# Half of the softmax exponentials in one batch, and a layer of eight groups as straight code

**Trace summary.** One profiled execution on the slowest core, in us unless ns is written; L12 is line 12 of the kernel. 1 busy time (PEld: TensorE's weight loads), 2 busy tenths in 40 slices (PEclk: granted clock), 3 DMA queues, 4 the chain that ended last, 5 costly groups with the idle time before them and its releaser, 6 DMA issues.

```text
span 4107.8 us, 143562 instructions
## 1 busy us (share of the span) xinstructions
PE 3771.3 (92%) x51008; PEld 3054.4 (74%) x51008; DVE 3131.0 (76%) x4905; ACT 3240.6 (79%) x8954; POOL 2568.1 (63%) x3259
## 2 busy tenths in 40 slices
PE   5999699996899999999899998999989999899995
PEld 5888688884677777777777776777767777677774
DVE  7999544444788878878788887888878888788883
ACT  4888577774788878888788887888878888788883
POOL 3333332323777777767777777777777777777771
PEclk9999899998999999999999999999999999999998
DMA  2000000000112111111112111121111211111111
GB/s 84 0 0 0 5 0 0 0 0 21 30 34 58 39 29 43 48 41 36 31 43 54 35 36 32 39 58 31 35 39 37 54 36 34 41 32 39 37 33 41
DMA packets 128483, 131.86 MB, mean 32 GB/s; under 512 B 72001, under 2 KB 81474, under 8 KB 127170
## 3 DMA queue, kind: packets, MB, share of 16 engines
q1 hardware_dynamic: 128066, 126.27, 12.7%
HBM read 23.46 MB, written 2.10 MB: 6 GB/s over the span
## 4 chain that ended last, share of the span: by engine, by line
PE 49%; issue 16%; DVE 10%; POOL 10%; ACT 5%; SPq 5%; DMA 4%; POOLq 1%; DVEq 0%; ACTq 0%
PE bank L1396 6%; PE bank L1663 5%; DVE tu L1207 5%; PE bank L1398 4%; PE bank L1397 4%; PE bank L1647 4%; PE bank L1624 4%; PE bank L1465 4%; POOL rsb L596 3%; PE bank L1443 3%; SPq L463 3%; PE bank L1477 2%; POOL P L634 2%; PE bank L1674 2%; DMA QP<-PTs 2%
## 5 line engine op out<-in xcount | busy, mean ns | idle before, releaser
L596 POOL TENSOR_TENSOR rsb<-tu 128x512 f32<-128x512 f32 x768 | 1013.4, 1323 | 174.0 <-DVE tu L1207 135.4
L1207 DVE TENSOR_TENSOR tu<-bank,tabs 128x1024 f32<-128x1024 f32 x768 | 918.6, 1220 | 201.6 <-POOL rsb L596 76.1
L914 ACT ACTIVATE P<-bank,nb,rn 128x64 f32<-128x64 f32 x3072 | 959.0, 452 | 31.5 <-POOL nb L618 28.7
L558 POOL TENSOR_TENSOR P<-P,ri 128x512 f32<-128x512 f32 x256 | 266.1, 1039 | 590.2 <-DVE ri L1114 590.2
L1396 PE MATMUL bank<-W_high,yTh 128*128 128x512 f32 x1152 | 534.7, 464 | 85.3 <-DVE tu L1207 50.0
L634 POOL TENSOR_TENSOR P<-P,ri 128x1024 f32<-128x1024 f32 x192 | 367.5, 1914 | 292.8 <-DVE ri L1242 288.5
L1624 PE MATMUL bank<-ident,rsb 128*128 128x128 f32 x3072 | 463.0, 281 | 5.6 <-issue 2.7
L1398 PE MATMUL bank<-W_high,yTl 128*128 128x512 f32 x1152 | 460.4, 400 | 0.0
L1397 PE MATMUL bank<-W_low,yTh 128*128 128x512 f32 x1152 | 459.6, 399 | 0.0
L1624 PEld LDWEIGHTS bank<-ident,rsb 128*128 128x128 f32 x3072 | 355.3, 142 | 109.5 <-issue 57.2
L627 POOL TENSOR_TENSOR rsb<-rsb,rn 128x512 f32<-128x512 f32 x384 | 400.9, 1049 | 26.0 <-issue 22.1
(11 more groups left out here) (136 smaller groups left out, 8562.4 us busy)
## 6 DMA issues: line engine op xcount, KB each, us to landing
QP<-PTs SPq DMA_DIRECT2D x672, 64.0 KB, 2.0
V<-PTs SPq DMA_DIRECT2D x672, 64.0 KB, 2.0
W<-attn_w_dram SPq DMA_DIRECT2D x5, 1536.0 KB, 7.3
xs<-XB SPq DMA_DIRECT2D x48, 128.0 KB
xs<-XB SPq DMA_DIRECT2D x48, 127.0 KB
W<-attn_w_dram SPq DMA_DIRECT2D x5, 512.0 KB, 3.7
F<-up_w_dram SPq DMA_DIRECT2D x6, 384.0 KB, 7.1
XA<-x_dram SPq DMA_DIRECT2D x4, 512.0 KB, 6.1
```

Of the source, the lines that this page charges most:

```text
L596: pool.tensor_tensor(r, t[:, 0], t[:, 1, :, ::-1, :], ALU.add).then_inc(C.rsum.sem, 1)
L914: e = act.activation(pv[:, h], SPS[r][:, c * 2 * WIN:(c + 1) * 2 * WIN].rearrange("t (b k) -> t b k", b=2), ACT.Exp, bias=nb[:, r * 8 + c: ...
L1207: dve.tensor_tensor(t, ps, tb, ALU.mult).then_inc(C.rotated.sem, 1)
```

**Starting point.**

| | us |
| --- | --- |
| median of 3 runs | 4115.17 (4109.91 to 4122.7) |
| the profiled execution, time | 4109.6 |
| the profiled execution, span | 4107.8 |
| TensorE busy | 3771.3 (92% of the span) |
| ScalarE busy | 3240.6 (79%) |
| VectorE busy | 3131.0 (76%) |
| GpSimd busy | 2568.1 (63%) |
| chain that ended last: TensorE, and issue | 49%, 16% |

**Computes.**

```python
def attn_layer(x, Wqkv, qs, ksc, Wo):
    ...
    q = l2norm(q) * qs
    k = l2norm(k) * ksc
    ...
    q = q * cos * scale + rotate_half(q) * sin * scale
    k = k * cos * inv + rotate_half(k) * sin * inv
    out = local_attention(q, k, v)          # softmax over a window of 64 keys, 16 heads of 64
    return out.transpose(0, 2, 1, 3).reshape(b, n, INNER) @ Wo

def ffn_layer(x, g, bln, W1, b1, W2, b2):
    ...
    a, gate = jnp.split(xn @ W1 + b1, 2, -1)
    return a * jax.nn.gelu(gate, approximate=False) @ W2 + b2

for i in range(DEPTH):                      # 6
    x = attn_layer(shift_tokens(x), Wqkv[i], q_scale[i], k_scale[i], Wo[i]) + x
    x = ffn_layer(shift_tokens(x), ln_g[i], ln_b[i], W1[i], b1[i], W2[i], b2[i]) + x
```

**Patch.** Heads 0 to 7 keep one exponential each, read from the scores' bank. For heads 8 to 15 GpSimd now makes the Q part unit length as it does with K, VectorE adds the negated row maximum to the scores and writes them to the probabilities' tile, and ScalarE takes the exponential of all eight heads in one instruction. All eight groups of a layer are straight code inside the loop over the layers; the next layer's weights are loaded after the third group. The split of the feed-forward weights becomes a step of its own in the third group. The order of turns is new on every engine.

```diff
             def refill_up(self, operation, g):
+                if self.kind == "layer" and self.g == g:
+                    operation(self.layer)
...
-            def steady(layer, before, kind):
-                with nc.Fori(0, NFB - ENTRY, engines=[eng.engine], hint_back_edge=True) as j:
-                    turns(Group(layer, before, j + ENTRY, kind))
...
             def later(layer, before):
-                for g in range(ENTRY):
+                for g in range(NFB):
                     turns(Group(layer, before, g, "layer"))
-                if between:
-                    between(layer)
-                steady(layer, before, "loop")
-
-            with eng.Fori(0, LAYERS - 2 if between else LAYERS - 1) as i:
+                    if between and g == 2:
+                        between(layer)
+
+            with nc.Fori(0, LAYERS - 2 if between else LAYERS - 1, engines=[eng.engine], hint_back_edge=True) as i:
                 later(i + 1, i)
...
# SyncE
             def turns(t):
+                t.unit(spread, -4)
                 t.block(shift_state, -2)
                 t.unit(spread, -3)
                 t.unit(spread, -2)
                 t.unit(spread, -1)
-                t.unit(spread, 0)
                 t.refill(load_wo)
...
# GpSimd
-                    q = rn[:, p * 2 * H:p * 2 * H + 16].rearrange("t (c r) -> t r c", r=2)[:, r]
-                    pool.tensor_tensor(nb[:, r * 8:r * 8 + 8], mx[:, r * 8:r * 8 + 8], q, ALU.mult)\
+                    q = rn[:, p * 2 * H:p * 2 * H + 8].rearrange("t (c r) -> t r c", r=2)[:, r]
+                    pool.tensor_tensor(nb[:, r * 8:r * 8 + 4], mx[:, r * 8:r * 8 + 4], q, ALU.mult)\
...
+                    t.unit(unit_length, -2, 1)
...
# ScalarE
+                    act.wait_ge(C.below.sem, C.below.of(n, r + 1))
...
-                    for c in range(8):
+                    for c in range(4):
...
+                def exps_rest(w):
+                    n, p = w.n, w.p
+                    act.wait_ge(C.below.sem, C.below.of(n, 2))
+                    pv = PL[p].rearrange("t (b k) -> t b k", b=2)[:, :, 8 * WIN:16 * WIN]
+                    act.activation(pv, pv, ACT.Exp).then_inc(C.prob.sem, 1)
...
# VectorE
+                def below(w, r):
+                    n, p = w.n, w.p
+                    dve.wait_ge(C.rowmax.sem, C.rowmax.of(n, r + 1))
+                    pv = PL[p].rearrange("t (b c r k) -> t c r b k", b=2, c=8, r=2)[:, 4:8, r]
+                    dve.tensor_tensor(pv, SPS[r][:, BANK // 2:BANK].rearrange("t (c b k) -> t c b k", c=4, b=2),
+                                      mx[:, r * 8 + 4:(r + 1) * 8].unsqueeze(2).unsqueeze(3).to_broadcast([T, 4, 2, WIN]),
+                                      ALU.add).then_inc(C.below.sem, 1)
...
-                    t.block(statistics, -2)
-                    t.unit(update, -4)
-                    t.unit(rowmax, -2, 1)
...
+                    t.unit(evac_low, 1)
+                    t.unit(clamp, 0)
                     t.block(statistics, -2)
...
# TensorE
-                    if i >= 2:
-                        pe.wait_ge(C.normed.sem, C.normed.of(n, i - 1))
+                    if i:
+                        pe.wait_ge(C.normed.sem, C.normed.of(n, i))
                     else:
-                        pe.wait_ge(C.rsum.sem, C.rsum.of(n, i + 1))
+                        pe.wait_ge(C.rsum.sem, C.rsum.of(n, 1))
...
+                    pe.wait_ge(C.below.sem, C.below.before(n, 2))
                     pe.wait_ge(C.prob.sem, C.prob.before(n, 2))
```

More of the change, by code:

```diff
@@ L57 @@
 DOWN_COLS = G_AT + 2
-ENTRY = 4
 class Counter:
@@ L356, in unit @@
                 w.last = self.kind == "drain" and w.u == UNITS - 1
-                if self.kind in ("layer", "loop"):
+                if self.kind == "layer":
                     w.behind = self.layer * NFB + self.g + (c // FB - NFB)
@@ L393, in all_layers @@
         def all_layers(eng, turns, between=None):
-            def steady(layer, before, kind):
-                with nc.Fori(0, NFB - ENTRY, engines=[eng.engine], hint_back_edge=True) as j:
-                    turns(Group(layer, before, j + ENTRY, kind))
-            for g in range(ENTRY):
+            for g in range(NFB):
                 turns(Group(0, None, g, "entry"))
-            if between:
-                between(0)
-            steady(0, None, "first")
+                if between and g == 2:
+                    between(0)
             def later(layer, before):
-                for g in range(ENTRY):
+                for g in range(NFB):
                     turns(Group(layer, before, g, "layer"))
-                if between:
-                    between(layer)
-                steady(layer, before, "loop")
-            with eng.Fori(0, LAYERS - 2 if between else LAYERS - 1) as i:
+                    if between and g == 2:
+                        between(layer)
+            with nc.Fori(0, LAYERS - 2 if between else LAYERS - 1, engines=[eng.engine], hint_back_edge=True) as i:
                 later(i + 1, i)
@@ L417, in all_layers @@
                 turns(Group(LAYERS, LAYERS - 1, g, "drain", blocks=False))
-            for g in range(ENTRY):
+            for g in range(4):
                 turns(Group(LAYERS, LAYERS - 1, g, "drain", units=False))
@@ L606, in newton @@
                     pool.wait_ge(C.newton.sem, C.newton.of(n, 3))
-                    pool.wait_ge(C.prob.sem, C.prob.before(n, 2, 2))
+                    pool.wait_ge(C.prob.sem, C.prob.before(n, 3, 2))
                     a = slice(w.p * 2 * H, (w.p + 1) * 2 * H)
@@ L653, in split_xnT, with up_low @@
                                        ALU.subtract).then_inc(CF.xnT_low.sem, 1)
[L654 to L659, removed]
+                def up_low(l):
+                    pool.wait_ge(ffnw_high, l + 1)
+                    hold(pool)
+                    pool.tensor_tensor(WF_low[:, :], F1[:, :], WF_high[:, :].bitcast(FP32), ALU.subtract)\
+                        .then_inc(ffnw_split, 1)
                 def split_low(l, c):
@@ L669, in turns @@
                 def turns(t):
+                    t.unit(rotate_sum, -2, 2)
+                    t.unit(normalise, -4)
+                    t.unit(rotate_sum, -2, 3)
+                    t.unit(newton, -2)
+                    t.unit(unit_length, -2, 1)
+                    t.unit(bias, -3, 0)
+                    t.unit(bias, -3, 1)
                     t.unit(unit_length, -2, 2)
+                    t.unit(unit_length, -2, 3)
+                    t.unit(stage, 0)
+                    t.unit(rotate_sum, -1, 0)
@@ L671, in turns @@
+                    t.unit(rotate_sum, -1, 1)
                     t.refill(split_low, 0)
-                    t.unit(stage, 0)
-                    t.unit(unit_length, -2, 3)
                     t.refill(split_low, 1)
-                    t.unit(rotate_sum, -1, 0)
-                    t.unit(bias, -3, 1)
-                    t.unit(rotate_sum, -1, 1)
+                    t.unit(normalise, -3)
+                    t.unit(rotate_sum, -1, 2)
                     t.refill(split_low, 2)
-                    t.unit(rotate_sum, -1, 2)
+                    t.unit(rotate_sum, -1, 3)
@@ L680, in turns @@
+                    t.unit(stage, 1)
                     t.refill(split_low, 3)
-                    t.block(split_xnT, -3)
-                    t.unit(rotate_sum, -1, 3)
-                    t.unit(normalise, -3)
+                    t.unit(newton, -1)
                     t.unit(bias, -2, 0)
-                    t.unit(stage, 1)
-                    t.unit(newton, -1)
+                    t.unit(unit_length, -1, 1)
+                    t.unit(bias, -2, 1)
                     t.unit(unit_length, -1, 2)
+                    t.unit(rotate_sum, 0, 0)
@@ L688, in turns @@
                     t.unit(unit_length, -1, 3)
-                    t.block(make_rstd, -2)
-                    t.unit(rotate_sum, 0, 0)
-                    t.unit(bias, -2, 1)
                     t.unit(rotate_sum, 0, 1)
+                    t.unit(normalise, -2)
                     t.unit(rotate_sum, 0, 2)
-                    t.unit(normalise, -2)
+                    t.unit(rotate_sum, 0, 3)
+                    t.unit(newton, 0)
+                    t.unit(bias, -1, 0)
+                    t.unit(bias, -1, 1)
@@ L695, in turns @@
+                    t.unit(unit_length, 0, 1)
                     t.refill(split_low, 4)
-                    t.unit(bias, -1, 0)
-                    t.unit(rotate_sum, 0, 3)
+                    t.unit(rotate_sum, 1, 0)
+                    t.unit(unit_length, 0, 2)
                     t.refill(split_low, 5)
                     t.unit(stage, 2)
[L700 to L703, removed]
+                    t.unit(rotate_sum, 1, 1)
@@ L704, in turns @@
+                    t.block(split_xnT, -3)
                     t.unit(unit_length, 0, 3)
-                    t.unit(rotate_sum, 1, 1)
+                    t.unit(normalise, -1)
```

(160 more changed lines are left out.)

107 lines of the change are left out of this document (38 added, 69 removed).

**Forecast.** TensorE was taken to bound the kernel in the layers, busy 58.60 of 60.20 us in a loop group. 4115 - 35 - 33 gave about 4047 us, with 3960 to 4130 holding it 8 times in 10.

**Effect.** Change in run time: -0.69%.

The changed kernel takes 4087.34 us (median of 4 runs, 4083.31 to 4089.76) against 4114.36 us for the kernel before: a ratio of 0.9931 with a 95% interval of 0.9913 to 0.9949. It is faster by 27 us, 0.7%; 4047 us had been predicted.

What follows compares the result with a forecast made beforehand.

Steps and rivals of the forecast that it cites:

- The second dip: Next weights issued ahead of the shifted state, TensorE losing some 6.5 us a layer: gone in five layers, 33 us.
- The opening group: Each layer's first group, 74.50 us, 14.3 over a loop group: half back, 7 us in five layers, 35 us.
- The steady groups: Loop groups within a layer, bounded by TensorE: stay at 60 us, as hardly anything moved lies on the path.
- The rival way to the slower side: Extra GpSimd pass and add lengthen projection to scores, 1 us unhidden in 192 units: 190 us lost, about 4240 us; slower 0.22.
- The sum: Whole kernel: 4115 us less 35 at the layers' openings and 33 at the delayed shifted state, about 4047 us.

**Why the prediction was right about the direction and wrong about the size.**

The main cause of the 27 us is the place of one pair of transfers. The next layer's weights used to be issued right ahead of the transfer of the shifted state, which then landed 12.14 us later and held VectorE (4.09 us in the layer that was looked at) and with it TensorE (3.24 us). The change issues them a group earlier, into 13 us in which the queue has nothing else to send, and VectorE no longer waits for the shifted state at all. Put back in front of the shifted state, with all else of the change kept, the kernel took 4119.9 us, as long as the kernel before (ratio 1.0009); moved in the kernel before, with nothing else of the change, they gave 4099.4 us against 4122.9 us. The rest of the change, half of the exponentials in one batch, straight code and the new order, comes to nothing in the sum, because it wins in some places what it loses in others.

**The second dip: right.** 6.5 us in each of five layers, 33 us in all, were predicted to go. The three groups around it became 8.2 us shorter a layer, 4.1 us where the two transfers alone were moved; where the other half comes from was not separated. The reason given was in part wrong: that the state is read later doesn't do it by itself, because with the weights put right ahead of the state it was the next scatter (a transfer that hands probabilities to TensorE) that came late, and TensorE waited 4.20 us for it. What counted here is that the weights go out while the queue has nothing else to send.

**The opening group: wrong, and this is the step that failed.** It said that with ScalarE relieved and the splits spread out half of the 14.3 us by which the opening group was longer than a loop group would come back, 7 us in five layers, 35 us. The two stretches of the opening (from a layer's last group to the next layer's second) went from 135.2 to 138.5 us, 3.3 us longer. Inside it, the way from layer to layer became 3.3 us shorter, for reasons that no run separates; the following group became 6.6 us longer. Most of that loss is a new wait at the head of the queue: the load of the output weights waits for the last unit of the layer before, whose output projection the new order puts into the second group, and it stands ahead of the first unit's scatters in the queue engine's list. TensorE stood still for 5.42 us and went on at a lower clock. With that load issued behind the scatters, the changed kernel took 4060.9 us (0.9852 of the kernel before, where the change alone has 0.9931), 33 us less, and the group became 5.6 us shorter. The prediction looked for the opening's cost in the splits alone and read the new list of the queue engine only where it helped. At the layer's start itself the trace of the changed kernel shows something other than a wait for a split:

```profile
2466.27 1.46 PE L1686 MATMUL bank<-KT,QP 64*32 64x32 f32 x128
2471.34 5.40 PE L1759 MATMUL bank<-F,gT 128*128 x24 [3.61 <-issue]
```

These are TensorE's last instruction of a layer and its first of the next: it pauses 3.61 us on the way back to the loop's start, for nothing that the profile shows, and the same 24 matmuls that take 2.94 us elsewhere take 5.40 us after it. The pause is not new. The kernel before has it at the same place, ahead of the first projection in a layer's list, 3.14 to 4.36 us at three of the four returns to the loop's start and none where the loop is first entered; in the opening that the prediction read:

```profile
2494.10 0.49 PE L1396 MATMUL bank<-W_high,yTh 128*128 128x512 f32 x1 [3.28 <-issue]
```

That projection belongs to the layer before and uses weights that were split long ago. So part of the 14.3 us that the prediction put down to the splits was never a wait for a split; GpSimd did wait 3.71 us there for a high part, and what each cost was not separated. The Trainium skill, in "Runtime: NRT & Kernel Launch", section "Instruction fetch mechanics", says that a taken branch whose target isn't in the stretch of code already fetched breaks the sequential prefetch and costs a fetch stall. These pauses would fit it, but the loop of four groups in the kernel before, which takes such a branch too, shows none, so no run here shows that they are a fetch.

**The steady groups: right in the sum, wrong in the reason.** They were put at 60 us as before, and they are (60.5 and 60.2 us). The work was priced well (GpSimd 49.5 us a group where about 50 were predicted, VectorE 56.0 where about 54 were). The reason was that TensorE bounds these groups and that hardly anything moved between the other engines lies on the path. Taking the parts of the change apart disproves it: the batch in the old order makes the groups 62.4 us and the kernel 4203.9 us, and the new order without the batch makes them 66 us and the kernel 4364.2 us. Straight code was not priced at all: with order and batch kept and a loop for the last four groups, those groups take 65.6 to 66.8 us and the kernel 4203.4 us, with TensorE itself pausing 3.25 to 3.91 us at the loop's returns. The parts pay for each other, so that nothing is left over in a steady group. The rival way to the slower side, that the added passes come into the path, is real in the old order; the new order hides it.

**The sum.** 33 and 35 us were to be won. Worked out from the group lengths, five layers won 5 x 8.2 = 41 us at the second dip and lost 5 x 3.3 = 16 us at the opening, 25 us together, against 27 us measured. This takes the same for a fifth layer from the mean of four; in the two executions that were profiled, 19.8 us apart, those four layers hold 20.9 us.

**What to carry to other kernels.**

A queue that serves its requests in order is a resource like an engine: look for the bulk load that stands ahead of a small transfer on the path, and for the request that waits at the head of the queue while ready ones stand behind it; moving one line of this kind was worth as much here (33 us) as the whole change (27 us). When an order of work is exchanged as a whole, follow every request of the queue engine through the new order, with what it waits for, before pricing the engines' work. Equal lengths of the steady groups don't show that their parts are off the path: undo the parts one at a time.

**What the runs showed of the hardware that was not expected.**

A pause costs TensorE more than its length. After 3.51 us without work the granted clock was 0.57 over the next 4 us, a mean that lies near the lower of its two levels (1.2 of 2.4 GHz), and 24 matmuls that take 2.94 us at the full clock took 4.57 us; after the 3.61 us at a layer's start they took 5.40 us.

Scatters issued behind a bulk load were held already at their issue: the first two pieces took 5.58 us on the queue engine 8 us after the weights had been issued (5.76 us in the kernel before), and some 1.15 us in a free queue. The Trainium skill, in "DMA: Bandwidth & Descriptors", section "Queues, rings and completion order", says that each DMA engine takes the requests of one issuer's ring in order; the trace of the kernel before agrees, with 12.14 us for a shifted state behind loads of 1.5 and 0.4 MB.

The way back to a loop's start can be free or cost microseconds. With the last four groups of the changed kernel made a loop again, a layer took 21.7 us more, 5.4 us an iteration, with 3.25 to 3.91 us of pause at each return from the second layer on and a lower clock after it; the loop over the same four groups in the kernel before shows no pause, while its loop over the layers does. What decides it stays open.
